# One more share of a scaled sum moved from VectorE to ScalarE and GpSimd, and ScalarE's table sets loaded by hand

## What was changed

In a group, the second half of 11 units instead of 8 goes by ScalarE's copy and GpSimd's addition: units 1, 3, 4, 5, 7, 8, 9, 11, 12, 13 and 15 instead of the odd ones. VectorE keeps units 2, 6, 10 and 14 of the second half. The waits of TensorE on bank 5 and the counts of the semaphores follow. ScalarE's automatic loads of activation tables are replaced by loads written by hand: one set serves Exp and Ln, one Silu, one GELU; in each group there is a load of the Silu set ahead of the Silu instructions and a load of the Exp and Ln set behind them, and the GELU set is loaded at the start of the last stage's main part.

```diff
--- before.py
+++ after.py
@@ -58,6 +58,11 @@
 
         def sems(names):
             return [sem(n) for n in names.split()]
+
+        SET_EXP_LN, SET_SILU, SET_GELU = "natural_log_exp_and_others", "silu_and_others", "gelu_and_others"
+
+        def table_set(which):
+            nc.scalar.preload_act_table_set(which)
 
         bank = [ctx.enter_context(nc.psum_tensor(f"bank{i}", [P, 512], F32)) for i in range(8)]
 
@@ -178,6 +183,7 @@
             @block.scalar
             def _(act):
 
+                table_set(SET_EXP_LN)
                 act.wait_ge(ld_s4, 16)
                 nc.scalar.activation(tmp[0][:, :], log_dt, ACT.Exp)
                 nc.scalar.activation(tmp[1][:, :], inv_a, ACT.Exp).then_inc(s4_exp, 1)
@@ -191,6 +197,7 @@
                     nc.scalar.activation(k_sb[:, i, :], bank[BANKS[i]][:, :], ACT.Copy).then_inc(k_evac, 1)
 
                 a = nc.scalar.activation
+                table_set(SET_SILU)
                 act.wait_ge(cls_done, upto("xnt"))
                 a(xnt[:, :, :], bank[3][:, 0:L].rearrange("p (j t) -> p j t", j=KL), ACT.Copy).then_inc(cls_done, 1)
                 act.wait_ge(cls_done, upto("inproj"))
@@ -554,7 +562,13 @@
                 act=dict(xnt=1, xin=(2, 4), silu=(5, 5), xd=6, dtv=(7, 8), u=8, lnw=9, dtxt=(12, 13), xtt=9, logit=10),
                 dve=dict(stats1=0, xn=1, conv=(3, 4), fix=9, dt=10, yg=(1, 2), o=5, ln2=5, stats3=7, xt=8),
                 pe=dict(xnt=1, inproj=(2, 3, 4, 5), xd=5, dtv=(6, 7), bc=9, dtxt=(12, 13), ygt=(1, 1), out=4, xtt=9, logit=10))
-            NY1, NYP = NS // 2, NS // 2 - 1
+            APART = (1, 3, 4, 5, 7, 8, 9, 11, 12, 13, 15)
+            NAP = len(APART)
+            NY1, NYP = NS - NAP, NAP - 1
+
+            def added_before(n):
+                return sum(m not in APART for m in range(n))
+
             block = stage.enter_context(nc.Block("mamba"))
 
 
@@ -688,9 +702,9 @@
                                          ALU.mult, ALU.mult).then_inc(bx_ready, 1)
 
                 def yp_of(g, s, n):
-                    if n % 2 and n > 1:
-                        i = n // 2
-                        pool.wait_ge(cy_ready, NY1 * g + i + 1)
+                    if n in APART[1:]:
+                        i = APART.index(n)
+                        pool.wait_ge(cy_ready, NAP * g + i + 1)
                         wait(pool, yp_added, NYP * g + i - 1)
                         g_.tensor_tensor(yp[:, s, :], yp[:, s, :], cy[:, i % 2, :], ALU.add).then_inc(yp_added, 1)
 
@@ -788,8 +802,8 @@
                             act.wait_ge(ht_ready, 2 * g * NS + c + 1)
                             a(yt[:, s, c, :], bank[4 + c][:, :], ACT.Copy, scale=bc[:, s, c, 1 + NS:2 + NS])\
                                 .then_inc((y0_added, y1_added)[c], 1)
-                    if n % 2:
-                        i = n // 2
+                    if n in APART:
+                        i = APART.index(n)
                         act.wait_ge(ht_ready, 2 * (g * NS + n) + 2)
                         if i == 0:
                             dst = yp[:, s, :]
@@ -824,6 +838,8 @@
                         unit(f"xin{kk}")
                         wait(act, conv_ready, 2 * g)
                         a(xin[:, 2 * kk:2 * kk + 2, TAPS:], P_BANK[:, :].rearrange("p (k t) -> p k t", k=2), ACT.Copy).then_inc(pu_took, 1)
+                    if n == turn["silu"][0]:
+                        table_set(SET_SILU)
                     for kk in range(2):
                         if n != turn["silu"][kk]:
                             continue
@@ -832,6 +848,8 @@
                         unit(f"z{kk}")
                         wait(act, gated, g - 1)
                         a(zs[:, s, 2 * kk:2 * kk + 2, :], P_BANK[:, :].rearrange("p (k t) -> p k t", k=2), ACT.Silu).then_inc(pu_took, 1)
+                    if n == turn["silu"][1]:
+                        table_set(SET_EXP_LN)
                     if n == turn["xd"]:
                         unit("xd")
                         a(xdt[:, :], P_BANK[0:XD, 0:GT], ACT.Copy).then_inc(pu_took, 1)
@@ -912,12 +930,12 @@
                 def add_of(g, s, n):
                     it = g * NS + n
                     for c in range(CH):
-                        if n == 0 or (c == 1 and n % 2):
+                        if n == 0 or (c == 1 and n in APART):
                             continue
                         dve.wait_ge(ht_ready, 2 * it + c + 1)
                         scale = bc[:, s, c, n + 1 + NS:n + 2 + NS]
                         done = (y0_added, y1_added)[c]
-                        dve.wait_ge(done, it if c == 0 else NY1 * g + n // 2)
+                        dve.wait_ge(done, it if c == 0 else NY1 * g + added_before(n))
                         v.scalar_tensor_tensor(yt[:, s, c, :], bank[4 + c][:, :], scale, yt[:, s, c, :], ALU.mult, ALU.add)\
                             .then_inc(done, 1)
 
@@ -1025,10 +1043,12 @@
 
                         if c == 0:
                             wait(pe, y0_added, it)
-                        elif n % 2:
-                            pe.wait_ge(y1_added, NY1 * g + n // 2 + 1)
+                        elif n == 0:
+                            wait(pe, cy_ready, NAP * g)
+                        elif n - 1 in APART:
+                            pe.wait_ge(cy_ready, NAP * g + APART.index(n - 1) + 1)
                         else:
-                            wait(pe, cy_ready, NY1 * g + n // 2)
+                            pe.wait_ge(y1_added, NY1 * g + added_before(n))
                         for k in range(KD):
                             last = nc.tensor.transpose(bank[4 + c][:, k * P:(k + 1) * P], hs[:, n % 2, k, c * P:(c + 1) * P], ident[:, :])
                         last.then_inc(ht_ready, 1)
@@ -1274,6 +1294,7 @@
                     if not (isinstance(e, int) and e == NE - 1):
                         rows_high(e + 1)
 
+                table_set(SET_GELU)
                 rows_high(0)
                 gelu(0)
                 with act.Fori(1, NE - 1) as e:
```

## What the kernel has to compute

```python
def selective_state_space_layer(x, ...):            # per sequence; x is the layer-normed input
    x_inner, z = split(x @ in_proj_w.T)
    xc = silu(causal_conv(x_inner, 4 taps) + conv_b)
    x_dbl = xc @ x_proj_w.T                          # 1 + 16 + 16 columns
    dt = softplus(x_dbl[..., :1] @ dt_proj_w.T + dt_proj_b)
    Bs, Cs = x_dbl[..., 1:17], x_dbl[..., 17:]
    dA  = exp(dt * A[n]);  dBx = dt * Bs[n] * xc     # for each of 16 states n
    h_t = dA_t * h_(t-1) + dBx_t                     # 256 time steps, 512 channels
    y   = sum over n of C[n] * h[n]  + D * xc
    out = (y * silu(z)) @ out_proj_w.T + residual;   layer norm
```

## The kernel as it stood

| | |
|---|---|
| time, median of 3 runs | 1133.35 us (1131.73 to 1133.49) |
| the profiled execution's own time | 1134.34 us |
| its span in the trace | 1132.5 us |
| mean granted TensorE clock | 0.862 |
| TensorE matmul busy | 780.5 us (69%) |
| VectorE busy | 884.4 us (78%) |
| ScalarE busy | 514.0 us (45%) |
| GpSimd busy | 686.3 us (61%) |

### One profiled run, no edit

The page is one execution under the profiler, slowest core; times in us unless marked ns, Lnnn a source line. Parts: engine busy times, 40 slices in busy tenths (PEclk is TensorE's granted clock), DMA queues, the critical chain, the costliest instruction groups (busy, mean ns, idle before and its releaser), DMA issues. The chain is left out here.

```text
span 1132.5 us, 18970 instructions
## 1 busy us (share of the span) xinstructions
PE 780.5 (69%) x5998; PEld 703.1 (62%) x5998; DVE 884.4 (78%) x1549; ACT 514.0 (45%) x1124; POOL 686.3 (61%) x750
## 2 busy tenths in 40 slices
PE   0423343777878768878686687664238999999997
PEld 0413232656677556766575566653127999999997
DVE  7899821999999999999999999995584654565652
ACT  0100014685585657565766666541005433344431
POOL 4956513566585675866756757662335576776763
PEclk9995565989889889698998999987658999999999
DMA  3000010000000100100001000000212333424220
GB/s 130 6 14 20 20 57 1 29 1 1 23 25 1 47 4 11 38 1 26 23 3 47 1 10 29 1 19 1 93 41 95 101 98 118 131 80 125 95 61 27
DMA packets 36574, 46.85 MB, mean 41 GB/s; under 512 B 14118, under 2 KB 27324, under 8 KB 36226
## 3 DMA queue, kind: packets, MB, share of 16 engines
q1 hardware_dynamic: 29570, 33.07, 9.0%
q0 software_dynamic: 6912, 12.66, 3.7%
HBM read 33.57 MB, written 11.81 MB: 40 GB/s over the span
## 5 line engine op out<-in xcount | busy, mean ns | idle before, releaser
L906 DVE TENSOR_TENSOR_SCAN hs<-da,h,bank 128x256 f32<-128x256 f32 x512 | 339.2, 722 | 11.3 <-PE bank L1017 8.9
L1033 PE MATMUL bank<-ident,hs 128*128 128x128 f32 x1024 | 166.7, 311 | 124.2 <-DVE yt L921 109.9
L1033 PEld LDWEIGHTS bank<-ident,hs 128*128 128x128 f32 x1024 | 132.2, 160 | 156.7 <-DVE hs L906 120.6
L780 ACT ACTIVATE da<-dt,neg_a 128x256 f32<-128x256 f32 x512 | 214.8, 500 | 1.8 <-issue 1.6
L687 POOL TENSOR_SCALAR bx<-dtxt,bc 128x512 f32<-128x512 f32 x256 | 186.2, 746 | 13.5 <-ACT dtxt L861 10.4
L1017 PE MATMUL bank<-ident,bx 128*128 128x128 f32 x1024 | 158.8, 307 | 2.9 <-POOL bx L687 2.9
L1568 PE MATMUL bank<-w2s,hts 128*112 128x256 f32 x1152 | 140.1, 281 | 12.0 <-DVE hts L1422 10.6
L1568 PEld LDWEIGHTS bank<-w2s,hts 128*112 128x112 f32 x1152 | 135.6, 175 | 14.0 <-issue 14.0
L1017 PEld LDWEIGHTS bank<-ident,bx 128*128 128x128 f32 x1024 | 141.3, 163 | 3.9 <-POOL bx L687 3.1
L921 DVE SCALAR_TENSOR_TENSOR yt<-bank,bc,yt 128x512 f32<-128x512 f32 x176 | 123.5, 727 | 2.2 <-PE bank L1033 2.2
L1557 PE MATMUL bank<-xes,w1s 128*128 128x322 f32 (+1 forms) x768 | 117.9, 315 | 1.2 <-DVE xes L1401 1.2
(11 more groups left out here) (243 smaller groups left out, 1273.3 us busy)
## 6 DMA issues: line engine op xcount, KB each, us to landing
w<-in_c_fc SPq DMA_DIRECT2D x8, 1024.0 KB, 5.1
w<-in_c_proj SPq DMA_DIRECT2D x8, 1024.0 KB
k_scr<-k_sb SPq DMA_DIRECT2D x8, 256.0 KB, 2.8
k_in<-k_scr SPq DMA_DIRECT2D x64, 32.0 KB, 2.2
x_res<-xn SPq DMA_DIRECT2D x8, 256.0 KB, 2.3
k_res<-k_in SPq DMA_DIRECT2D x8, 256.0 KB, 2.3
out<-h SPq DMA_DIRECT2D x8, 256.0 KB, 2.4
xt_scr<-xt SPq DMA_DIRECT2D x8, 256.0 KB, 2.3
```

The source lines that it names most:

```text
L780: ins = a(da[:, n % 4, k, :], dt[:, s, k, :], ACT.Exp, scale=neg_a[:, k, n:n + 1])
L906: ins = v.tensor_tensor_scan(hs[:, n % 2, k, :], da[:, n % 4, k, :], bank[2 * (n % 2) + k // 2][:, (k % 2) * GT:(k % 2 + 1) * GT], h0[:, k ...
L1033: last = nc.tensor.transpose(bank[4 + c][:, k * P:(k + 1) * P], hs[:, n % 2, k, c * P:(c + 1) * P], ident[:, :])
```

## A guess before measuring

VectorE was taken to bound the middle stage. From 1133.35 us, 15.6 us came off for additions, 4 us were added back and 2 us came off for loads: 1119.8 us, predicted as 1120 us, range 1113.5 to 1129.

## On the chip

Run time went down by 1.0%.

The changed kernel took 1122.15 us (median; 1119.52 to 1122.94) against 1133.42 us before: ratio 0.9895, 95% interval 0.987 to 0.9919. Measured again on another occasion it took 1124.80 us against 1134.97 us: ratio 0.9918, interval 0.9898 to 0.9937. So it is faster by about 10 to 11 us. The profiled execution of the changed kernel, 1119.52 us with a span of 1117.7 us, is the fastest of its series; its difference to the span before, 14.8 us, is therefore larger than that of the medians, 11.3 us.

The account below looks back on a forecast made before the run.

Parts of the forecast that it names:

- VectorE sets the pace: Middle stage, about 190 to 780 us: VectorE bounds it, busy 68.3 us of a 70 us window; other engines have room.
- The 15.6 us that the prediction gave to the additions: Middle stage: 24 additions leave VectorE, each worth about 0.65 us, 15.6 us in all.
- The deduction of 4 us: Middle stage: 4 us of the gain lost, as TensorE's lower clock holds steps and unit 4's copy delays its projections.
- GpSimd's three more additions lie off the path: Each middle-stage group: GpSimd gets 3 more additions of 1.278 us, 3.8 us in about 71 us, off the path.
- The copy ahead of the Silu: ScalarE's order, middle stage: unit 4's copy pushes TensorE's projection units back by up to 2.5 us, mostly into slack.
- Two us for the loads by hand: Middle stage's start and first GELU: table loads written by hand give about 2 us.

## Review

### Why the prediction was right, and where its sum was not

**VectorE sets the pace.** The prediction read from VectorE's busy time and its few waits that each VectorE instruction removed in the middle stage would shorten it. It did. From the first scan to the last, the stage went from 578.5 to 565.2 us, and 24 additions fewer took 15.9 us off VectorE's busy time, 0.66 us each, since an addition of 0.72 us overlaps its predecessor a little. This is the main cause of the gain. With the table loads by hand alone the kernel took 1132.90 us against 1133.81 us before (ratio 0.998); with the three more units alone 1127.82 us (ratio 0.9946); with both 1122.15 us against 1133.42 us (ratio 0.9895). The 15.6 us that the prediction gave to the additions agree with the 15.9 us.

**The deduction of 4 us had about the right size and the wrong cause.** The prediction took off 4 us because TensorE, at its lower clock, would hold steps of the stage, and because the copy of unit 4, ahead of the Silu, would delay it. Neither held VectorE more than before: its idle time between first and last scan fell from 17.3 to 15.7 us, at a granted clock of 0.90 against 0.89. What took part of the gain back was longer instructions on VectorE itself, 4.2 us of convolution (15.9 - 4.2 + 1.6 of idle time makes the 13.3 us). That the 4 us came near these 4.2 us is luck. The convolution, with the same 84 instructions, went from 50.3 to 54.5 us: GpSimd's addition of unit 4, which is new, falls into the second convolution block of each group, and the block takes 4.19 us with it and 3.31 us without. With that addition put one iteration later and nothing else altered, the block was back at 3.30 us and the convolution at 48.9 us. So the step that failed is that GpSimd's three more additions lie off the path because GpSimd has room. They have room in time, but the one of unit 4 held VectorE while it ran.

The Trainium skill bears on this: "SBUF — State Buffer", in its section on the two separate sides, states that VectorE and GpSimd share one pair of ports as an exclusive lock, which a VectorE instruction wants when it runs in a two-port mode or has two inputs in SBUF, and that the other engine waits for a whole instruction. The traces agree: the convolution (xin and cv from SBUF) had one instruction of 1368 ns in the block with the addition, where the block's median was 562 ns, and single instructions of the normalization xt took from 0.40 to 1.36 us; the scans and the additions into yt, with one input from PSUM, stayed at 722 and 724 ns beside 24 more GpSimd additions.

**The copy ahead of the Silu was foreseen, and it is harmless.** The prediction said that unit 4's copy, ahead of the Silu in ScalarE's order, would push TensorE's projections back, mostly into slack. TensorE's input projections now wait 17.1 us for ScalarE where they had idled 3.2 us in all, and VectorE waits no longer than before. With unit 6 in place of unit 4, which takes this copy away, the projections idled 3.1 us and the kernel took 1120.89 us, the same as with unit 4's addition put later (1120.37 us).

**Two us for the loads by hand.** The prediction gave the loads 2 us, at the middle stage's start and at the first GELU. At the start they are there: the first scan came at 195.7 instead of 197.7 us, with the first input projection slow in both (3.51 and 3.37 us). But TensorE's clock moves that path as much: in other executions with the same instructions up to there it came at 197.3 to 198.4 us, with two or three input projections at 3.78 instead of 1.99 us. With two such projections, it came at 199.2 us with automatic loads and at 197.5 us with the loads by hand. At the first GELU nothing was left. It came 1.6 us sooner, counted from the start of the last stage (45.4 instead of 47.0 us), but the third pair of GELU instructions came no sooner (48.5 after 48.4 us), because those behind the first pair then waited for TensorE. The last stage took 321.4 us after 321.5 us.

Beside the eleven units, the stretch of scans was 569.5 us with automatic loads instead of 565.2 us: 2.95 us of that in longer VectorE instructions and 1.3 us in idle time. Of the 2.95 us, 2.1 us are two pairs of the normalization xt that took 2.2 us instead of 1.1 us, and how many pairs are that long changes from one execution of a kernel to the next (none and five of seven in two executions of the kernel with the addition put later). So what the loads by hand are worth in this stretch stays open.

**The size of the sum.** The forecast was 13.6 us less than before, and the medians differ by 11.3 us. The terms above come from the fastest execution, which gained 14.8 us of span. A second trace of the changed kernel had the same stretch of 565.2 us, but its first scan came 1.8 us and its last stage took 2.0 us more. The changed kernel's spread between executions is thus as large as what the sum missed.

**What stays open.** How much the collision with the convolution costs in time. Side by side, the kernel with the addition put later took 1122.35 us against 1124.80 us, and the intervals of their ratios overlap. One of its two traces showed the stretch 3.9 us shorter than the changed kernel's, the other 2.4 us longer, because there the normalization xt took 13.2 us instead of 7.8 us. In that trace five of seven pairs of xt instructions took 2.2 us instead of 1.1 us. They need not come from moving the addition: one pair of seven was as long with the table loads by hand alone, where GpSimd has no addition of unit 4 at all.

### What to carry to other kernels

Where VectorE sets the pace, moving an instruction off it is worth its length less what the instruction does to VectorE in its new place. That GpSimd has room does not make an addition on it free; look at which VectorE instructions it runs beside, and compare their mean length before and after, since longer instructions show up as busy time and not as a wait. Where two engines hit each other in fixed positions of a loop, moving one instruction can shift the hit to another: unit 6 in place of unit 4 shortened the convolution and lengthened xt by 2.9 us. So the sum over all of VectorE's groups has to be compared, not the one group that was mended. And a hit can come and go between executions of one kernel, so a difference of a few us needs more than one trace.

### What the runs showed of the hardware that was not expected

The same VectorE instruction, a normalization of 128x256 floats, took 596 ns on average in one execution and 980 ns in another of the same kernel, while its distance to GpSimd's instructions differed by 0.02 us. Five of seven pairs were long in that execution, at 2.18 to 2.20 us instead of about 1.1 us; with automatic table loads two of seven were, and with the table loads by hand alone one of seven. TensorE's granted clock ahead of the first scan was 0.62 in five executions and 0.75 in one, for the same instructions. At the lower level a projection of eight matmuls took 3.78 us instead of 1.99 us, which moved the first scan by up to 2.7 us, more than the 2.0 us by which the change brought it forward.
